# Moving where tiles start, where registers are read, where the gate is made, and the order of the end, in a fused gated-attention and expert kernel

## The edit

Units begin in step 2, place 4, and place 7 of the steps 4, 7, 10 and 13 has none; the last unit stays where it was. The registers with a tile's experts are read up to four tiles ahead, behind work of the places 1 to 5. The bias of the gate is added in place 4 of a block's own step, its tanh made in place 5 and its product in place 6. For the last block bias, tanh and product are made within step 14, into another buffer. At the end the last block's `past_sums` and states go ahead of sums of x on all queues, VectorE makes `gate_back` of block 13 in place of block 1 (GpSimd has 1 to 12), `gate_out` of the last two blocks stands elsewhere among GpSimd's products, and x is held in five banks by turns.

```diff
@@ -39,9 +39,8 @@
 RING = 14
 SILU = 5
 PADS = NC + RING + 4
-FIRST_STEP = 3
+FIRST_STEP, FIRST_PLACE = 2, 4
 LENT = 2
-UNITS = 8
 GROUPS = 4
 GT = NT // GROUPS
 GB = GT // TILES
@@ -196,8 +195,12 @@
 
         PROJ_SLOTS = (1, 2, 4, 5)
         STATE_SLOTS = (1, 2, 3, 4)
+
+        READ_BEHIND_DOWN, READ_BEHIND_STATE = {2: 1, 3: 2, 4: 3, 5: 4}, {1: 1, 2: 2, 3: 3, 4: 4}
         PAIRS_OF_SLOTS = (SLOTS + 1) // 2
         CONSTS = 44
+
+        FREE_PLACES = [8 * (step - FIRST_STEP) + 7 - FIRST_PLACE for step in (4, 7, 10, 13)]
 
         def wait(eng, s, value):
             if value > 0:
@@ -205,9 +208,16 @@
 
         def units(step, e, ahead):
 
-            at = 8 * (step - FIRST_STEP) + e + ahead
-            u = UNITS * (at // 8) + at % 8
-            return u if at % 8 < UNITS and 0 <= u < SLOTS else None
+            at = 8 * (step - FIRST_STEP) + e - FIRST_PLACE + ahead
+            u = at - sum(p < at for p in FREE_PLACES)
+            return u if at not in FREE_PLACES and 0 <= u < SLOTS else None
+
+        def pair_to_turn(step, e):
+
+            if step == FIRST_STEP and e < FIRST_PLACE:
+                return None
+            u = units(step, e, 3)
+            return u // 2 if u is not None and u % 2 == 0 else None
 
         def last_of_pair(v):
             return min(2 * v + 2, SLOTS)
@@ -218,18 +228,17 @@
 
 
         FAR = blocks - 2
-        OWN = (0, 1, FAR, FAR + 1)
+        OWN = (0, FAR - 1, FAR, FAR + 1)
         LEFT = tuple(b for b in range(blocks) if b not in OWN)
 
         def held(b):
 
-            return (misc_ps[b % 2] if b < 4 else (misc_ps[0], misc_ps[1], y_ps[1], state_ps)[b % 4])
+            return misc_ps[b % 2] if b < 4 else (misc_ps[0], misc_ps[1], y_ps[1], state_ps, h_ps[0])[(b - 4) % 5]
 
 
         BY_POOL = (1, 3)
 
         ROUTE = 33
-        LAST_UNIT_STEP = FIRST_STEP + (SLOTS + UNITS - 1) // UNITS - 1
 
         block = ctx.enter_context(nc.Block())
 
@@ -311,6 +320,9 @@
         def q_of(b):
             return q_dec[:, :, :] if b + 1 < blocks else q_dec2
 
+        def gate_of(b):
+            return (gate[b % 2] if b + 1 < blocks else gate_t)[:, :, :]
+
         def o_of(b):
             return o[:, :, :] if b + 1 < blocks else o2
 
@@ -329,7 +341,7 @@
             wait(eng, o_n_done, m + 1)
             wait(eng, gate_done, m + 1)
             wait(eng, go_turned, m)
-            eng.tensor_tensor(go[:, :, :], o_n[:, :, :], gate[m % 2][:, :, :], ALU.mult).then_inc(go_done, 1)
+            eng.tensor_tensor(go[:, :, :], o_n[:, :, :], gate_of(m), ALU.mult).then_inc(go_done, 1)
 
         def gate_back(eng, b, done):
             eng.wait_ge(block_in[b], 16 * 3)
@@ -445,20 +457,18 @@
                     u = units(k, e, -5)
                     if u is not None:
                         send_back(u)
+                    if LENT < k and e == (4 if k < FAR else 0):
+                        add_bias(pool, k)
                     if LENT <= k - 1 < blocks and e < 2:
                         outer(pool, k - 1, 2 + e)
                     if LENT <= k - 1 < FAR - 1 and e == 7:
                         gate_out(pool, k - 1)
-                    if k == FAR and e == 6:
-                        add_bias(pool, k + 1)
                     if LENT <= k < blocks and e == 6:
                         key_decay(pool, k)
                         query_decay(pool, k)
                         outer(pool, k, 0)
                     if LENT <= k < blocks and e == 7:
                         outer(pool, k, 1)
-                    if LENT <= k < FAR and e == 7:
-                        add_bias(pool, k + 1)
 
 
             outer(pool, FAR, 2)
@@ -469,13 +479,12 @@
             query_decay(pool, FAR + 1)
             for i in range(TILES):
                 outer(pool, FAR + 1, i)
-            for b in LEFT[:4]:
-                gate_back(pool, b, gated_pool)
+            gate_back(pool, LEFT[0], gated_pool)
             gate_out(pool, FAR)
-            for b in LEFT[4:-2]:
+            for b in LEFT[1:7]:
                 gate_back(pool, b, gated_pool)
             gate_out(pool, FAR + 1)
-            for b in LEFT[-2:]:
+            for b in LEFT[7:]:
                 gate_back(pool, b, gated_pool)
 
         @block.scalar
@@ -606,10 +615,12 @@
                         keep_attn(k - 2, misc_ps[1])
                     if k == 1 and e == 0:
                         gate_tanh(0)
-                    if 1 <= k and e == 2:
+                    if k == FAR and e == 2:
                         gate_tanh(k)
                     if e in PROJ_SLOTS:
                         copy_proj(k + 1, PROJ_SLOTS.index(e))
+                    if 1 <= k < FAR and e == 5:
+                        gate_tanh(k)
                     if e == 6:
                         if k == FAR:
                             gate_tanh(k + 1)
@@ -647,13 +658,14 @@
                 step(k)
             def hold(b):
 
-                if b < 4:
-                    wait(act, summed, b - 1)
-                    wait(act, cross_added, FAR + 1 if b == 1 else 0)
-                else:
-                    wait(act, cross_added, FAR + 2 if b == 6 else 0)
-                    wait(act, qs_done, 4 * blocks if b == 7 else 0)
-                    wait(act, summed, {4: 3, 5: 4}.get(b, b - 3) if b not in (6, 7) else 0)
+                if b == 1:
+                    act.wait_ge(cross_added, FAR + 1)
+                elif b == 6:
+                    act.wait_ge(cross_added, FAR + 2)
+                elif b in (7, 8):
+                    act.wait_ge(qs_done, 4 * blocks)
+                elif b >= 2:
+                    act.wait_ge(summed, b - 1 if b < 6 else b - 4)
                 act.activation(held(b)[:, :].rearrange("p (t d) -> p t d", d=P), xs[:, TILES * b:TILES * b + TILES, :],
                                ACT.Copy).then_inc(x_held, 1)
 
@@ -663,23 +675,22 @@
             wait(act, e_done, 3 * blocks)
             hold(0)
             keep_go(FAR - 1, turn_ps)
-            keep_attn(FAR - 1, h_ps[1])
             squares(FAR)
-            hold(1)
             turned_query(FAR + 1, y_ps[1])
             head_ln(FAR)
             head_rstd(FAR)
+            keep_attn(FAR - 1, h_ps[1])
+            hold(1)
+            keep_go(FAR, turn_ps)
+            squares(FAR + 1)
             hold(2)
             hold(3)
-            keep_go(FAR, turn_ps)
-            squares(FAR + 1)
-            hold(4)
             head_ln(FAR + 1)
             head_rstd(FAR + 1)
-            for b in range(5, 10):
+            for b in range(4, 9):
                 hold(b)
             keep_go(FAR + 1, turn_ps)
-            for b in range(10, blocks):
+            for b in range(9, blocks):
                 hold(b)
 
         @block.vector
@@ -920,8 +931,8 @@
             def gate_silu(b):
                 wait(dve, bg_added, b + 1)
                 wait(dve, gate_t_done, b + 1)
-                wait(dve, go_done, b - 1)
-                dve.scalar_tensor_tensor(out=gate[b % 2][:, :, :], in0=gate_t[:, :, :], scalar=1.0, in1=proj[b % 2][:, :, CO:CO + P],
+                wait(dve, go_done, b - 1 if b + 1 < blocks else 0)
+                dve.scalar_tensor_tensor(out=gate_of(b), in0=gate_t[:, :, :], scalar=1.0, in1=proj[b % 2][:, :, CO:CO + P],
                                          op0=ALU.add, op1=ALU.mult).then_inc(gate_done, 1)
 
             def gated(b):
@@ -1022,18 +1033,21 @@
 
             for k in range(FAR + 1):
                 for e in range(8):
-                    u = units(k, e, 3)
-                    if u is not None and u % 2 == 0:
-                        keep_slots(u // 2)
+                    if k == FIRST_STEP and e == FIRST_PLACE:
+                        keep_slots(0)
+                    if pair_to_turn(k, e) is not None:
+                        keep_slots(pair_to_turn(k, e))
+                    if 1 <= k < FAR and e == 6:
+                        negative_abs(k + 1)
+                        gate_silu(k)
                     if units(k, e, -2) is not None:
                         add_second(units(k, e, -2))
                     u = units(k, e, -4)
                     if u is not None and (u % 2 == 1 or u == SLOTS - 1):
                         silu_of(u // 2)
-                    if 1 <= k < FAR and e == 6:
-                        negative_abs(k + 1)
                     if k == FAR and e == 5:
                         negative_abs(k + 1)
+                        add_bias(dve, k + 1)
                     if 1 <= k and e == 5:
                         head_var(k - 1)
                     if lent(k - 1) and e < 2:
@@ -1050,19 +1064,22 @@
                         log_gate(k)
                     if k == 1 and e == 0:
                         gate_silu(0)
-                    if 1 <= k <= LENT and e == 0:
+                    if k == 0 and e == 0:
+                        add_bias(dve, 0)
+                    if 1 <= k <= LENT and e == 2:
                         add_bias(dve, k)
-                    if 1 <= k and e == 3:
```

(56 more changed lines are left out.)

## What the kernel has to compute

```python
xn = layernorm(x)
q, k, v = heads(xn @ Wq), heads(xn @ Wk * SCALE), heads(xn @ Wv)      # 16 heads, 4 and 8 values
log_gate = log_sigmoid(heads(xn @ Wg1 @ Wg2)) / 16
o = scan: state = state * exp(log_gate) + k (x) v; o = q . state       # along the 256 tokens
s = (silu(xn @ Wg + bg) * normalised(o)) @ Wo
g = silu(sum over the top 2 of 8 experts: weight * gelu(xn @ w1[e]) @ w2[e])
out = x + s * g
```

## Baseline

| what | value |
|---|---|
| median of three runs | 497.48 us |
| the profiled execution | 496.19 us, span 494.3 us |
| TensorE busy | 364.4 us (74%) |
| VectorE | 350.1 us (71%) |
| GpSimd | 306.1 us (62%) |
| ScalarE | 277.3 us (56%) |
| chain that ended last | PE 53%, DVE 15%, issue 14%, POOL 8%, ACT 7% |

### Its profile

The page is one execution under the profiler, slowest core; times in us unless marked ns, Lnnn a source line. Parts: engine busy times, 40 slices in busy tenths (PEclk is TensorE's granted clock), DMA queues, the critical chain, the costliest instruction groups (busy, mean ns, idle before and its releaser), DMA issues.

```text
span 494.3 us, 11449 instructions
## 1 busy us (share of the span) xinstructions
PE 364.4 (74%) x2909; PEld 272.8 (55%) x2909; DVE 350.1 (71%) x807; ACT 277.3 (56%) x608; POOL 306.1 (62%) x340
## 2 busy tenths in 40 slices
PE   0534245565789898989898989899898989875542
PEld 0423122222458676777777776777776767753222
DVE  7986878587676767768584858575767677474995
ACT  1565164424467656675758485747666665744342
POOL 5618877777062838475656648384838474667971
PEclk9999999586999999999999999999999999995875
DMA  5976111233210110212111111111011211011847
GB/s 148 262 210 111 44 44 55 83 114 113 54 33 23 29 50 28 56 31 56 31 53 34 52 33 50 39 41 51 28 56 29 56 28 33 18 34 56 294 124 216
DMA packets 49931, 35.82 MB, mean 72 GB/s; under 512 B 6681, under 2 KB 45345, under 8 KB 49873
## 3 DMA queue, kind: packets, MB, share of 16 engines
q1 hardware_dynamic: 44912, 24.83, 18.4%
q0 software_dynamic: 4960, 10.27, 6.7%
HBM read 16.93 MB, written 18.14 MB: 71 GB/s over the span
## 4 chain that ended last, share of the span: by engine, by line
PE 53%; DVE 15%; issue 14%; POOL 8%; ACT 7%; SPq 1%; DMA 1%; DVEq 0%; POOLq 0%; ACTq 0%
PE y_ps L1239 15%; PE state_ps L1169 10%; PE h_ps L1229 4%; POOL slots L419 3%; PE h_ps L1231 3%; PE h_ps L1230 3%; DVE qs L899 2%; PE misc_ps L1205 2%; PE misc_ps L1107 2%; ACT row L487 2%; PE misc_ps L1265 2%; PE misc_ps L1109 1%; PE misc_ps L1108 1%; PE turn_ps L1212 1%; PE misc_ps L1178 1%
## 5 line engine op out<-in xcount | busy, mean ns | idle before, releaser
L439 POOL DMA_INDIRECT mixed<-silu,slot x91 | 91.9, 1010 | 101.5 <-DVE silu L969 88.5
L1239 PE MATMUL y_ps<-w_sb,h_act 128*128 x728 | 102.7, 284 | 20.6 <-ACT h_act L566 9.5
L1239 PEld LDWEIGHTS y_ps<-w_sb,h_act 128*128 128x128 f32 x728 | 88.4, 191 | 28.0 <-issue 27.5
L959 DVE SCALAR_TENSOR_TENSOR mix<-y_ps,slot,ya 128x128 f32<-128x128 f32 x91 | 31.8, 349 | 76.0 <-ACT ya L571 75.8
L419 POOL DMA_INDIRECT slots<-row,place_u x64 | 64.5, 1007 | 30.8 <-issue 19.0
L1169 PE MATMUL state_ps<-kv,tri 128*128 128x512 f32 x120 | 68.2, 652 | 13.3 <-DVE qs L899 11.6
L566 ACT ACTIVATE h_act<-h_ps 128x512 f32<-128x512 f32 x91 | 54.4, 598 | 31.9 <-PE h_ps L1231 30.2
L506 ACT ACTIVATE proj<-misc_ps 128x448 f32<-128x448 f32 x64 | 34.5, 540 | 58.7 <-PE misc_ps L1109 58.7
L1229 PE MATMUL h_ps<-slot_t,w_hi 128*128 128x128 f16 x364 | 66.0, 219 | 1.5 <-issue 1.0
L1230 PE MATMUL h_ps<-slot_t,w_hi 128*128 128x128 f16 x364 | 65.9, 219 | 0.0
L1231 PE MATMUL h_ps<-slot_t,w_lo 128*128 128x128 f16 x364 | 65.9, 219 | 0.0
(11 more groups left out here) (269 smaller groups left out, 801.8 us busy)
## 6 DMA issues: line engine op xcount, KB each, us to landing
slot<-slots SPq DMA_DIRECT2D x91, 65.5 KB, 1.8
xs<-in_L_attn_inputs_dram SPq DMA_DIRECT2D x32, 128.0 KB, 2.7
out_dram<-xs SPq DMA_DIRECT2D x32, 128.0 KB, 2.0
slots<-pad SPq DMA_DIRECT2D x55, 65.5 KB
back<-mixed SPq DMA_DIRECT2D x7, 256.0 KB, 2.9
mixed<-silu,slot POOLq DMA_INDIRECT x91, 2.3
w_raw<-in_L_ffn_w_dram SPq DMA_DIRECT2D x1, 1024.0 KB, 7.4
w_sb<-in_L_ffn_w_dram SPq DMA_DIRECT2D x2, 512.0 KB, 9.1
```

What stands on the lines that cost most here:

```text
L439: pool.indirect_dma_start(mixed[:, :], bass.IndirectOffsetOnAxis(slot[u % RING][:, TOKEN:TOKEN + 1].bitcast(U32), 0), silu[u // 2 % SILU][ ...
L1239: m = pe.matmul(y_ps[u % 2][:, i * P:(i + 1) * P], h_act[u % 3][:, (2 * i + f) * P:(2 * i + f + 1) * P], w2_sb[f][:, bass.ds(experts[u][i] ...
```

## Expected

TensorE was taken to set the pace through the middle, busy 245.4 of 270 us. Gains of 4 + 3 + 0 + 2 + 2 = 11 us took 497.5 to 486.5 us, range 480 to 494.

## On the chip

The kernel now needs 5.1% more time.

The changed kernel takes 523.71 us (median of four, 522.54 to 524.42) against 497.78 us for the kernel before in the same series (497.19 to 499.64): ratio 1.0512, 95% interval 1.0475 to 1.0549. It is 5% slower, 26 us.

What follows compares the result with a forecast made beforehand.

Steps and rivals of the forecast that it cites:

- moved reads: Ahead of the second expert matmul (L1239): putting register reads behind work of slots 1 to 5 gains 4 us, half of 8.1.
- The early tiles: Four of 91 tiles move to step 2: 8 us out of dense steps, perhaps 5 given back in step 2, net 3 us.
- Barely waits: Step 2: slot loads begin at 126.0 us, first tile turned at 130.3, so starting about one slot sooner barely waits.
- The gate's places: Gate moved from slots 2 and 3 to 5 and 6: helps the states, burdens ScalarE before its table loads; counted zero.
- The way to the other side: Gate's tanh and product at slots 5 and 6 delay tile weighting 1.3 us in twelve steps, 15 us: about 501 us.
- The last step: Last step: ScalarE waited 2.70 us for GpSimd's bias sum, which VectorE now makes sooner; gain 2 us.
- The end: Kernel end: waits of 3.33 us (TensorE) and 2.74 us (GpSimd) addressed, with a second limit close behind; gain 2 us.

## Afterwards

### Why the prediction was wrong

The main cause of the 26 us is where TensorE reads the registers that hold a tile's experts. With these reads alone put back to their old places the changed kernel took 498.9 us in place of 523.7, and moving them alone in the kernel before took it from 498.9 to 538.0. The move takes a pair of reads out of each of the places 6, 7 and 0 of a step and puts a second pair into each of the places 2, 3 and 4; it is the second pairs that cost.

- **The forecast gave the moved reads a gain of 4 us, half of the 8.1 us of "issue" idle time ahead of the second expert matmul (the down matmul), and put their cost in the new places at nothing, without a reason. Both halves of this step failed.** First, that idle time was worth nothing that could be seen: with the reads of places 6, 7 and 0 left out altogether the kernel took 498.8 us against 499.0. TensorE arrived earlier at places where ScalarE and VectorE were the later ones, and waited there: between 160 and 430 us 18.4 us for the state product in place of 3.8. Second, the new places were not free. A second pair in places 2, 3 and 4, with nothing else altered, cost 1.24 us each and took the kernel from 499.0 to 541.2 us. In one such place the time from down matmul to down matmul grew from 3.09 to 4.24 us there, and to 4.28 in the changed kernel. Of these 4.28 only 0.42 are marked idle; the rest of the growth is spread ahead of and between the up matmuls, the first ones of the next tile. The Trainium skill ("Advanced Engine Details and Errata", Sequencer and Instruction Queues) states that an engine's sequencer pushes engine instructions into a queue and carries out control instructions itself, and that other engine instructions can be read and queued meanwhile. The places 1 to 5 of the kernel before, with one pair each and no "issue" gap in their rows, agree with that; places with two pairs show gaps behind the reads, so there the queue no longer hid them. That the reserve runs out is argued from the spacing; how deep it was is not in any row here.
- **The early tiles were to gain 3 us net (8 out of full steps, 5 given back in step 2); they cost 6 beside the moved gate and 13.7 alone.** The 2 us for each emptied place were about right for the three full steps where the gate was moved and the reads were not (24.0 to 24.5 us in place of 26.1 to 26.4). With the gate in its old place they brought little or nothing, and with the moved reads as well the same three steps took 27.8 to 27.9 us. The term that was far off is step 2: not 5 but about 10 us (from 134.1 to 143.9 us at its place 6 when only the tiles are added beside the moved gate), and 3 us more in step 3. An estimate: the four tiles' own work, 8 us by the forecast's 2 us each, and the waits around the first two turns of slots, 1.39, 0.81 and 1.06 us in that run, make 11 of these 13 us, so little of the work fell into idle time. "Barely waits" was wrong: in the changed kernel TensorE waited 2.93, 0.81 and 1.05 us around these turns, and behind that ran at a granted clock of 0.50 to 0.54 until 141 us. What the clock costs was not separated. With the reads put back the slow stretch lay earlier (0.67 from 124 to 134 us, 0.92 from 134 to 144), and place 6 of step 2 came at 143.9 us in place of 144.3.
- **The gate's places were to make no difference to the steps.** Right: with the gate and the end alone changed, a step takes 26.1 to 26.5 us, before 26.2 to 26.6. The way to the other side that the forecast named, the gate's tanh and product delaying the weighting at places 5 and 6, did not happen.
- **The last step was to gain 2 us from the earlier bias sum.** With gate and end alone step 14 is 2.2 us shorter, but the next piece, to the last block's exponentials, is 2.5 us longer, with the second state matmul now ahead of the decay. Of the gain 0.8 us is left at that point, less than the 1.1 that the steps up to the 13th had brought. That this order is what gives it back was not tried by itself.
- **The end was to gain 2 us.** Right: 2.5 us from the last block's exponentials to the end (39.2 to 36.7). Gate and end together measured 5.9 us by the medians, 3.3 by the profiled spans.

One part at a time, by medians: gate and end -5.9, then the tiles +6, then the moved reads +25. That chain ends at the changed kernel by construction, so its sum is no check. By itself each part gives another number (tiles +13.7, reads +39). In both kernels with moved reads TensorE has 26 us of "issue" ahead of the four kinds of work that stand behind a read, but with the reads alone moved it waited 20.7 us for VectorE's state products and 11.3 for gelu ahead of the up matmul, and in the changed kernel 7.4 and 5.6. The moved gate takes work from VectorE between the state products; that this is the reason is argued, not shown.

### What to carry to other kernels

Idle time ahead of an instruction is a gain only if nothing else is nearly as late; leave the suspected work out in one run and see what the kernel does, before moving it anywhere. A place that shows no idle time may still have no room for more: here one pair of register reads in a place of some 3 us was hidden and two were not, so such reads are better spread, and their price looked for in the spacing of the matmuls behind them, not only in the marked waits. Work that is started earlier on an engine with an in-order queue must have its data before that engine gets there, or all that stands behind it is late too.

### What was not expected of the hardware

- Two register reads on TensorE's queue cost the kernel nothing in one place (leaving out three pairs a step: -0.2 us), though a gap of 0.4 to 0.6 us stands behind them, and 1.24 us in another (adding three: +42.2 us over 34 pairs).
- Behind the crowded reads the matmuls are spaced out, in groups of three: twelve up matmuls took 1.11 us in place of 0.68 at a granted clock of 1.00 in both. The idle column does not show it, since each of the twelve is recorded with some 0.22 us and the next starts at most 0.20 us after it, where it started 0.06 us after it before. Over the whole kernel the busy time of TensorE grew by 11.9 us for the same 2909 matmuls, part of it by the lower clock told of next.
- After the waits for the first tiles the clock fell to its lower level (1.2 GHz). In the changed kernel TensorE was busy for 0.7 us of the 5 from 126 to 131 us, and the granted clock was 0.50 from 131 to 134, 0.54 from 134 to 141 and 1.00 behind that. The first up matmuls stand 0.11 us apart, from 141 us on 0.06:

```profile
134.52 0.31 PE L1243 MATMUL h_ps<-slot_t,w_hi 128*128 128x128 f16 x1
134.63 0.31 PE L1244 MATMUL h_ps<-slot_t,w_hi 128*128 128x128 f16 x1
...
141.44 0.22 PE L1243 MATMUL h_ps<-slot_t,w_hi 128*128 128x128 f16 x1
141.50 0.22 PE L1244 MATMUL h_ps<-slot_t,w_hi 128*128 128x128 f16 x1
```

  The Trainium skill ("TensorE: Matmul & The Clock Gate", Part 1) states that the array's clock is held at 1.2 GHz by default and that activity releases it; the rows agree, with a nearly idle stretch ahead of the fall.
- The mean granted clock of an execution says little here. With gate and end alone changed it was 0.884 in an execution of 492.7 us and 0.948 in one of 493.0 us, and the changed kernel had 0.64 in its first 100 us against 0.92 before, yet reached its first exponentials at 96.7 us, as before at 96.8: TensorE is idle for 60 of those 100 us.
